# Low-rank products of two chunks at once, from the split inputs, in a gated slot attention block

## The chip, the cores and the metric

The kernel runs on one core of one Trainium2 chip. The metric is the device time of one execution in microseconds, lower is better. The engines are named as the profile names them: PE (TensorE; PEld is its loading of stationary operands), DVE (VectorE), ACT (ScalarE), POOL (GpSimd) and SP (SyncE, which issues most DMAs).

## The reference, cut to what matters

Input: 4 sequences of 512 rows of width 512, fp32. The block is gated slot attention with 16 heads, a residual and a layer norm, and then a linear layer with a residual and a second norm. The change touches the slot scores `s` only, which come from a product of rank 16:

```python
q = (hs @ Wq.T).reshape(B, T, H, DK)          # k, v, g alike
s = hs @ Ws1.T @ Ws2.T + bs2                  # Ws1 is 16 x 512, Ws2 is 1024 x 16
s = jnp.clip(s, -CLAMP, CLAMP)...
z = cumlogsumexp(s, axis=2); es = exp(s); enz = exp(-z)
A = mask(q k^T) * scale
ok = enz * (A es);  qv = softmax(ok)
W2 = mask((qv * enz) es^T);  o = W2 v
out = (rms_norm(o) * g_norm_weight * silu(g)) @ Wo.T
x = layernorm(x + out); x = layernorm(x + x @ (weight * scale).T + bias)
```

## The kernel before, in words

The 2048 rows are 16 chunks of 128 rows (4 sequences of 4 chunks); the 16 heads are 4 groups of 4. The kernel takes 64 steps: group by group, and in a group chunk by chunk. A step has the number i (1 to 64) and, in its sequence, the place c (0 to 3); so i = 1, 5, 9, 13 have c = 0, and every odd i has c = 0 or 2. The order of the instructions on each engine is written out by hand; semaphores tie the engines together.

Precision: a factor x is split as x_hi + x_lo, both fp32r (a form of fp32 that TensorE takes in one instruction for a product; plain fp32 takes two), and a product is hi·hi + hi·lo + lo·hi. The inputs of a chunk are loaded to `hs_raw`, rounded to `hs_hi` on ACT, and `hs_lo = hs_raw - hs_hi` is made on POOL. `hs_hi` and `hs_lo` hold pairs of chunks, so that one matmul can stream 256 columns.

On PE, step i does, in this order: the q projection of chunk i+2 (`project_q`: 24 matmuls of a 128x128 stationary operand and 256 columns, lines 958, 960, 961); the slot products `okT` (line 1092, and line 1096 if c is not 0), whose stationary operands have 64 columns, so that two heads lie side by side in the array; four transposes of the gated output of step i-1 (line 973, not in step 1); `low_rank` (lines 1004 to 1010, called in line 1104); the K projection of the next step (`project`, line 941, 12 matmuls of 512 columns); two transposes (line 1119) and the product of the low-rank result with `Ws2` (line 1128); the V projection; the output product of step i-1 (into `bank_a`); the W2 products (lines 1159, 1163, stationary operands of 64 rows); turned sums (line 986); the G projection; transposes of k (line 973); the products with v (1183), the states (1188, 1193) and the scores of the next step (line 999).

`low_rank` computes u = Ws1·hs for one chunk in plain fp32 from `hs_raw`, with `ws1_raw` (64 columns for each quarter of the depth: three copies of the 16 rows, and 16 of zeros) as stationary operand. Quarters 0 and 2 go to PSUM rows 0 to 63 and quarters 1 and 3 to rows 64 to 127. It runs for chunks 1 and 2 before the first step, and for chunk i+2 in each of the steps 1 to 14; groups 2 to 4 use the results again. ACT then copies the bank twice (`u_hi`: `u_rounded` and `u_scaled`, 128 columns), and DVE joins both (`u_lo`) into the columns of `u_all` that line 1128 uses as stationary operand. The bank region `u_acc` shares its place with `ok_acc` of line 1119, so PE waits there for `u_hi_made`. In steps 1 to 14 SP waits for `u_mm` before it loads the next chunk to `hs_raw`.

Before the first step ACT runs `exp_s(0, 1)`, two roundings of inputs (`hs_split`), the copy of v, and then waits for the first G projection. DVE runs `make_enz`, `make_gate`, `mask_a(1)` and the split of the rest of `ws2` (line 687), and then waits for the q projection of step 1.

Of the kernel before, what the change touches and what calls it, by code (L numbers as in the profile page):

```python
# [21 lines left out]
P = 128  # L22
# [6 lines left out]
CHUNKS = BATCH * CB  # L29
STEPS = GROUPS * CHUNKS  # L30
KT = D // P
# [23 lines left out]
def gated_slot_attention_block(nc, hs_cols, hs_rows, w_groups, ws1, small_in, ffn_w, ffn_scale, ffn_bias, out):  # L55
    with ExitStack() as ctx:
        def sb(name, cols, dt=F32):
            return ctx.enter_context(nc.sbuf_tensor(name, [P, cols], dt))
# [4 lines left out]
        def sem(name):  # L63
            return ctx.enter_context(nc.semaphore(name))
# [17 lines left out]
        minus_half = sb("minus_half", HG)  # L82
        ws1_raw = sb("ws1_raw", KT * 64)
        scale_row = sb("scale_row", D)
        u_rounded, u_scaled = sb("u_rounded", P, F32R), sb("u_scaled", P)
        u_all = sb("u_all", CHUNKS * P, F32R)


# [40 lines left out]
        bank_s, bank_o = bank_wo[:, 0:512], bank_wo[:, 512:1024]  # L129
        slots_acc = okT_acc = bank_wo[:, H:2 * H]  # L130
        ok_acc = bank_wo[:, 512:512 + H]
        u_acc = bank_wo[:, 512:512 + P]

        def w2_of(h):
            start = 512 * (h % 2) + P * (h // 2)
# [28 lines left out]
        STATS, MEAN_VAR, VAR_EPS, NEG_MEAN, RSTD, SHIFT, ROWS = range(7)  # L164
        norms = []
        for name in ("first", "second"):
            norms.append([[sb(f"{name}_{what}{s}", n) for s in range(LAST)] for what, n in
                          (("stats", 6), ("mean_var", 2), ("var_eps", 1), ("neg_mean", 1), ("rstd", 1), ("shift", 1))])


        const_in, ws1_in, ws2_in, scale_in = sem("const_in"), sem("ws1_in"), sem("ws2_in"), sem("scale_in")
# [6 lines left out]
        w_in = [sem(f"w_in{s}") for s in range(2)]  # L178
        halves_set, consts_made, ws2_made = sem("halves_set"), sem("consts_made"), sem("ws2_made")
        u_mm, u_hi_made, u_made = sem("u_mm"), sem("u_hi_made"), sem("u_made")  # L180
        hs_hi_made, hs_lo_made = sem("hs_hi_made"), sem("hs_lo_made")
        w_hi_made, w_lo_made, wk_lo_made, wo_hi_made, wo_lo_made = [
            sem(n) for n in ("w_hi_made", "w_lo_made", "wk_lo_made", "wo_hi_made", "wo_lo_made")]
# [75 lines left out]

        def tiles_of(ap):  # L260
            return ap.rearrange("p (k t) -> p k t", t=P)

        def hs_loaded(j):
            return 16 * ((j - 1) // 2 + 1)
# [36 lines left out]
        def _(sp):  # L301
# [45 lines left out]
            def step(u, g, b, c, last, left):  # L347
                if left == CB - 1:

                    sp.dma_start(w_raw[1][:, :], ffn_w).then_inc(w_in[1], 16)  # L350
                    sp.dma_start(scale_row[:, :], ffn_scale.partition_broadcast(P)).then_inc(scale_in, 16)
                if left == 1:
                    sp.wait_ge(wf_hi_made, 1)
                    sp.wait_ge(wf_lo_made, 1)
                    for j in range(LAST):
                        load_row(j, j)
                if not left:
                    sp.wait_ge(k_summed, STEPS)
                    sp.dma_start(bias_row[:, :], ffn_bias.partition_broadcast(P)).then_inc(bias_in, 16)
                i = done(u, c)  # L360
                if i + 4 <= STEPS:
                    sp.wait_ge(hs_hi_made, i + 2)
                    sp.wait_ge(hs_lo_made, i + 2)
                    if i + 2 <= CHUNKS:
                        sp.wait_ge(u_mm, i + 2)
                    load_hs(c % 2, (i + 3) % CHUNKS)
                if c == 0 and last:
                    load_w(WQ, g + 1)
                if c == 3 and last:
                    sp.wait_ge(wk_lo_made, g + 1)  # L370
                    load_w(WG, g + 1)
                if c == 1 and left >= CB:
                    sp.wait_ge(wo_hi_made, u + 1)
                    sp.wait_ge(wo_lo_made, u + 1)
                    if last:
                        load_w(WK, g + 1)
                    else:
                        load_w(WO, g)
                if c == 2 and last:
                    w_split(g * 4 + 1, g * 3 + 1)  # L380
                    load_w(WV, g + 1)

                stores = parts_of((c + 1) % 2, u * (CB // 2) + (c + 1) // 2)
                if stores > 0:
                    sp.wait_ge(stored[(c + 1) % 2], stores * 16)
                row = u * CB + c
                load_x((c + 1) % 2, hs_rows[row] if row < CHUNKS else x_dram[row + 1])
                if row:
                    sp.wait_ge(part_made, row)
                    sp.dma_start(x_dram[row + CHUNKS], part[c % 2][:, :]).then_inc(stored[c % 2], 16)  # L390
                if c == 3 and last:
                    w_split(g * 4 + 4, g * 3 + 3)
                    load_w(WO, g + 1)
# [104 lines left out]
        def _(act):  # L498
            def copy(dst, src, scale=1.0):
                return act.activation(dst, src, ACT.Copy, scale=scale)  # L500

            def u_hi(n):

                act.wait_ge(u_mm, n)
                if n > 1:
                    act.wait_ge(u_made, n - 1)
                act.activation(u_rounded[:, :], u_acc, ACT.Identity, bias=one_row).then_inc(u_hi_made, 1)
                copy(u_scaled[:, :], u_acc, u_of_own).then_inc(u_hi_made, 1)

            def ws2_hi(a, b):  # L510
                copy(ws2_low[:, a:b], ws2_raw[:, a:b]).then_inc(ws2_made, 1)
# [12 lines left out]
            def hs_split(j):  # L524
                act.wait_ge(hs_in[(j - 1) % 2], hs_loaded(j))
                copy(in_pair(hs_hi, j), tiles_of(hs_raw[(j - 1) % 2][:, :])).then_inc(hs_hi_made, 1)

            def exp_s(slot, n):

                act.wait_ge(s_clipped, n)  # L530
                act.activation(es[slot][:, :], s_clip[:, :], ACT.Exp).then_inc(es_made, 1)
                act.wait_ge(es_made, n)
                copy(es_hi[slot][:, :], es[slot][:, :]).then_inc(es_hi_made, 1)
# [37 lines left out]
            ws2_hi(0, H)  # L571
            first_hi(WG)
            exp_s(0, 1)
            hs_split(3)
            hs_split(4)
            from_bank(v[0][:, :], bank_qv[:, :], v_mm, 1, v_made)
# [20 lines left out]
            def tick(t, s, turn=True):  # L597
                j, slot, there = staged(t, s, 1)
                if there and turn:
                    turned_x1(j, slot)  # L600
                j, slot, there = staged(t, s, 0)
                if there:
                    rows(FIRST, j, slot, x_row[slot], x1[slot])
                j, slot, there = staged(t, s, 4)
                if there:
                    if not isinstance(j, int) or j >= LAST:
                        act.wait_ge(z_out[slot], (j - slot) * (16 // LAST))
                    rows(SECOND, j, slot, y_row[slot], z[slot])
                    act.wait_ge(norm_sems[SECOND][ROWS], j + 1)
                    act.dma_start(out[j], z[slot]).then_inc(z_out[slot], 16)  # L610

            def step(u, g, b, c, last, left):
# [4 lines left out]
                    hs_split(i + 3)  # L617
                if not left:
                    tick(1, 1)
                if i > 1:  # L620
                    from_bank(oT_hi, bank_t[:, :], oT_mm, i - 1, oT_hi_made)
                if not left:
                    tick(2, 2)
                if i + 2 <= CHUNKS:
                    u_hi(i + 2)
                if last and c == 1:
                    act.wait_ge(q_mm, i + 2)
                    w_split(WQ, next_raw_in(WQ, g))
# [46 lines left out]
        def _(dve):  # L675
            def minus_hi(dst, src, hi):
                return dve.tensor_tensor(dst, src, hi.bitcast(F32), ALU.subtract)  # L677

            def u_lo(n):

                dve.wait_ge(u_hi_made, 2 * n)
                dve.scalar_tensor_tensor(u_all[:, P * (n - 1):P * n], u_rounded[:, :].bitcast(F32), u_of_hi,
                                         u_scaled[:, :], ALU.mult, ALU.add).then_inc(u_made, 1)

            def ws2_lo(a, b, n):
                dve.wait_ge(ws2_made, n)
# [97 lines left out]
            make_enz(0, 1)  # L784
            make_gate(0, 1)
            mask_a(1)
            ws2_lo(H, GROUPS * H, 5)

            def scale_ffn():
# [54 lines left out]
            def step(u, g, b, c, last, left):  # L844
# [10 lines left out]
                    lo(oT_lo, bank_t[:, :], oT_hi, oT_hi_made, i - 1, oT_lo_made)  # L855
                if not left:
                    tick(2, 2)
                if i + 2 <= CHUNKS:
                    u_lo(i + 2)
                if last and c == 3:  # L860
                    w_split_half(WV, g * 4 + 3, 1)
                dve.wait_ge(ok_mm, i)
# [74 lines left out]
        def _(pe):  # L937
# [63 lines left out]
                mm.then_inc(a_mm, 1)  # L1001


            def low_rank(slot):


                for k in range(KT):
                    mm = pe.matmul(u_acc[64 * (k % 2):64 * (k % 2) + 64, :], ws1_raw[:, 64 * k:64 * k + 64],
                                   hs_raw[slot][:, P * k:P * k + P], start=k < 2, stop=k >= 2, skip_group_check=True)
                mm.then_inc(u_mm, 1)  # L1010

# [56 lines left out]
            def step(u, g, b, c, last, left):  # L1068
# [3 lines left out]
                if i + 2 <= STEPS:  # L1072
                    pair, _ = half_of(i + 2)
                    pe.wait_ge(hs_hi_made, 2 * pair + 2)
                    pe.wait_ge(hs_lo_made, 2 * pair + 2)
                    pe.wait_ge(v_made, i)
                    if last and c == 2:
                        w_ready(g * 4 + 1, g * 3 + 1)
                    for k in range(KT):
                        mm = project_q(i + 2, bank_qv, k)  # L1080
                    mm.then_inc(q_mm, 1)

                if not left:
                    pe.wait_ge(states_made, carried(u, c - 1))
# [15 lines left out]
                if i > 1:  # L1100
                    pe.wait_ge(o_norm_made, i - 1)
                    transposes(o_gated).then_inc(oT_mm, 1)
                if i + 2 <= CHUNKS:
                    low_rank(now)
                if not left:
                    pe.wait_ge(cumsT_made, 2 * i)
                    turn_x1(1, 1)
# [5 lines left out]
                    project(WK, bank_kg, n).then_inc(k_mm, 1)  # L1113

                pe.wait_ge(ok_scaled, i)
                if i + 2 <= CHUNKS:
                    pe.wait_ge(u_hi_made, 2 * (i + 2))
                for r in range(2):
                    mm = pe.transpose(ok_acc[:, P * r:P * r + P], okT[:, P * r:P * r + P], ident)
                mm.then_inc(ok_mm, 1)  # L1120
# [178 lines left out]
```

## Time and profile before

| | |
|---|---|
| median of 3 runs | 1460.3 us (1459.96 to 1460.4) |
| profiled execution, its own time | 1457.91 us |
| its span, first to last instruction | 1456.1 us |
| granted TensorE clock, mean | 0.996 |
| PE busy / weight loads busy | 1426.3 us (98%) / 1204.2 us (83%) |
| DVE, POOL, ACT busy | 951.5 us (65%), 521.1 us (36%), 491.3 us (34%) |
| DMA | 97.06 MB, 67 GB/s mean |

A row of the profile's timeline has the start in us from the span's start, the duration, the engine, the line, the operation, the tiles (out<-in), the array's rows*columns used, the shape and the number of instructions merged in it; in brackets how long the engine had been idle before and what ended that. Starts of matmuls and of weight loads are recorded. The ends of matmuls are modelled and overlap, so that spacing is read from starts. A plain fp32 matmul shows as two instructions.

### The profile page before, as it was taken

Reading aid. Unit: us, or ns where it says so; the run is one execution under the profiler, and the core shown is the slowest. Engines: PE = TensorE matmul, PEld = TensorE weight load, DVE = VectorE, ACT = ScalarE, POOL = GpSimd, SP = SyncE. Lnnn points to the kernel's source line nnn. Section 1 sums busy time; section 2 is a strip of 40 time slices with the busy share of each in tenths; the row PEclk is TensorE's granted clock in tenths of the full one; section 3 lists DMA queues with packets and bytes.
Section 4 is the critical chain, followed back from the end, with each engine's and each line's share of the span. In section 5 each row is a group of like instructions: output and inputs, shape, how many; then the busy total and the mean of one; then the engine's idle time right before and its main releaser. Section 6 shows DMA issues by size and latency. Waiting matters only on the chain.

```text
span 1456.1 us, 23764 instructions
## 1 busy us (share of the span) xinstructions
PE 1426.3 (98%) x9664; PEld 1204.2 (83%) x9664; DVE 951.5 (65%) x1635; ACT 491.3 (34%) x965; POOL 521.1 (36%) x440
## 2 busy tenths in 40 slices
PE   5999999999999999999999999999999999999988
PEld 4888888888888888888888888888888888888876
DVE  5756666566765666567765656657675666657677
ACT  4323223233322323223432322223432222323356
POOL 3322333334433333234533323334432333333255
PEclk9999999999999999999999999999999999999999
DMA  5210111113211201112211110222222021201223
GB/s 203 81 36 33 66 44 59 37 64 120 75 69 44 72 23 55 62 57 97 102 66 30 54 64 26 70 73 67 87 80 66 24 72 44 69 26 66 66 99 118
DMA packets 39562, 97.06 MB, mean 67 GB/s; under 512 B 4384, under 2 KB 4512, under 8 KB 35616
## 3 DMA queue, kind: packets, MB, share of 16 engines
q1 hardware_dynamic: 36864, 90.85, 18.7%
q10 hardware_dynamic: 2592, 4.72, 0.9%
q8 instruction: 76, 1.25, 0.4%
q14 instruction: 30, 0.25, 0.1%
HBM read 74.58 MB, written 20.97 MB: 66 GB/s over the span
## 4 chain that ended last, share of the span: by engine, by line
PE 85%; POOL 7%; DVE 3%; issue 2%; ACT 2%; DMA 0%; POOLq 0%; SPq 0%; ACTq 0%; DVEq 0%
PE bank_kg L941 25%; PE bank_qv L941 13%; PE bank_a L941 12%; PE bank_t L973 6%; POOL o_gated L463 5%; PE bank_wo L1183 4%; PE bank_e L986 3%; PE bank_wo L1159 3%; POOL rms L461 2%; PE bank_a L999 2%; PE bank_qv L958 2%; PE bank_qv L960 2%; PE bank_qv L961 2%; PE bank_c L1188 2%; DVE sum_sq L907 2%
## 5 line engine op out<-in xcount | busy, mean ns | idle before, releaser
L461 POOL TENSOR_TENSOR rms<-var,minus_half 128x4 f32<-128x4 f32 x64 | 65.1, 1017 | 537.3 <-DVE var L910 537.3
L941 PE MATMUL bank_kg<-w_hi,hs_hi 128*128 128x512 f32 x512 | 207.9, 406 | 2.0 <-DVE w_lo L677 1.9
L941 PE MATMUL bank_kg<-w_hi,hs_lo 128*128 128x512 f32 x512 | 202.7, 396 | 0.0
L941 PE MATMUL bank_kg<-w_lo,hs_hi 128*128 128x512 f32 x512 | 201.9, 394 | 0.0
L941 PE MATMUL bank_a<-wo_hi,oT 128*128 128x512 f32 x512 | 174.6, 402 | 0.0
L958 PE MATMUL bank_qv<-hs_hi,w_hi 128*128 128x256 f32 x504 | 146.5, 291 | 9.0 <-DVE w_lo L677 9.0
L758 DVE RECIPROCAL enzT<-cumsT 128x256 f32<-128x256 f32 x64 | 112.2, 1752 | 63.8 <-ACT cumsT L551 51.7
L429 POOL TENSOR_TENSOR k_rot<-rope_a,rope_b 128x512 f32<-128x512 f32 x64 | 82.7, 1292 | 183.4 <-DVE rope_b L706 183.4
L960 PE MATMUL bank_qv<-hs_lo,w_hi 128*128 128x256 f32 x504 | 141.1, 280 | 0.0
L961 PE MATMUL bank_qv<-hs_hi,w_lo 128*128 128x256 f32 x504 | 141.0, 280 | 0.0
L424 POOL TENSOR_TENSOR qT<-rope_a,rope_b 128x512 f32<-128x512 f32 x64 | 82.7, 1292 | 160.7 <-DVE rope_b L718 160.7
L500 ACT ACTIVATE oT<-bank_t 128x512 fp32r<-128x512 f32 x63 | 37.6, 598 | 279.9 <-PE bank_t L973 279.9
L941 PEld LDWEIGHTS bank_kg<-w_hi,hs_lo 128*128 128x128 f32 x512 | 96.1, 188 | 23.1
L941 PEld LDWEIGHTS bank_kg<-w_hi,hs_hi 128*128 128x128 f32 x512 | 96.2, 188 | 22.4 <-issue 3.9
L941 PEld LDWEIGHTS bank_a<-wo_hi,oT 128*128 128x128 f32 x512 | 96.2, 188 | 18.6
L941 PEld LDWEIGHTS bank_kg<-w_lo,hs_hi 128*128 128x128 f32 x512 | 96.3, 188 | 17.6
L941 PE MATMUL bank_qv<-w_hi,hs_hi 128*128 128x512 f32 x256 | 102.7, 401 | 2.8 <-DVE w_lo L677 2.6
L895 DVE TENSOR_TENSOR part<-bank_a,part 128x512 f32<-128x512 f32 x63 | 43.4, 689 | 91.7 <-PE bank_a L941 91.7
L958 PEld LDWEIGHTS bank_qv<-hs_hi,w_hi 128*128 128x128 f32 x504 | 95.2, 189 | 9.0 <-issue 9.0
L941 PE MATMUL bank_qv<-w_lo,hs_hi 128*128 128x512 f32 x256 | 102.2, 399 | 0.0
L941 PE MATMUL bank_qv<-w_hi,hs_lo 128*128 128x512 f32 x256 | 102.1, 399 | 0.0
L418 POOL TENSOR_TENSOR hs_lo<-hs_raw,hs_hi 128x512 fp32r<-128x512 f32 x64 | 97.4, 1523 | 12.3 <-ACT hs_hi L500 12.3
(172 smaller groups left out, 3225.3 us busy)
## 6 DMA issues: line engine op xcount, KB each, us to landing
w_raw<-w_groups SPq DMA_DIRECT2D x28, 1024.0 KB, 5.0
hs_raw<-hs_cols SPq DMA_DIRECT2D x64, 256.0 KB, 2.8
x_scratch<-part SPq DMA_DIRECT2D x64, 256.0 KB, 2.0
part<-x_scratch SPq DMA_DIRECT2D x48, 256.0 KB, 2.8
part<-hs_rows SPq DMA_DIRECT2D x16, 256.0 KB, 3.0
w_raw<-x_scratch SPq DMA_DIRECT2D x16, 256.0 KB, 3.1
w_raw<-w_groups SPq DMA_DIRECT2D x14, 256.0 KB, 6.1
out<-gate ACTq DMA_DIRECT2D x8, 256.0 KB, 2.1
```

Of the source, the lines that this page charges most:

```text
L418: pool.tensor_tensor(in_pair(hs_lo, j), tiles_of(hs_raw[(j - 1) % 2][:, :]), in_pair(hs_hi, j).bitcast(F32), ALU.subtract).then_inc(hs_lo_ ...
L424: pool.tensor_tensor(qT[pair % 2][:, F * half:F * half + F], rope_a[:, :], rope_b[:, :], ALU.add).then_inc(q_summed, 1)
L429: pool.tensor_tensor(k_rot[slot][:, :], rope_a[:, :], rope_b[:, :], ALU.add).then_inc(k_summed, 1)
L461: pool.tensor_tensor(rms[:, :], var[:, :], minus_half[:, :], ALU.pow).then_inc(rms_made, 1)
L463: pool.tensor_tensor(per_head(o_gated[:, :]), per_head(o_gated[:, :]), over_columns(rms[:, :], DV), ALU.mult).then_inc(o_norm_made, 1)
L758: dve.reciprocal(enzT[:, :], cumsT[slot][:, :])
L941: mm = pe.matmul(dst, x, y, start=start and n == 0, stop=stop and n == 2, **kw)
L958: pe.matmul(out_cols, w_hi[WQ][:, w_cols], hi, start=k == 0 and x == 0, stop=False, skip_group_check=True)
L960: pe.matmul(out_cols, w_hi[WQ][:, w_cols], lo, start=False, stop=False, skip_group_check=True)
L961: mm = pe.matmul(out_cols, w_lo[WQ][:, w_cols], hi, start=False, stop=k == KT - 1, skip_group_check=True)
L973: mm = pe.transpose(bank_t[:, P * h:P * h + P], src[:, P * h:P * h + P], ident)
L1183: mm = pe.matmul(o_of(h), masked[:, head], v[now][:, head], start=False, stop=True, skip_group_check=True)
```

## The change

The low-rank products move to the odd steps i = 1, 3, ..., 13, and one call computes two chunks (i+2 and i+3). `ws1` is split once before the first step, on ACT (behind `exp_s(0, 1)`) and DVE (behind `mask_a(1)`), into `ws1_split`: for each quarter 64 columns of hi, and behind them 64 columns of lo. `low_rank_pair` takes, for each of the four quarters, one matmul with all 128 columns as stationary operand (hi in PSUM rows 0 to 63, lo in rows 64 to 127) and 256 columns of `hs_hi`, and one with the 64 hi columns and 256 columns of `hs_lo`, into rows 0 to 63. The call stands right behind `project_q`, ahead of the slot products, and not behind the transposes. The calls of `low_rank` before the first step stay. The copies of ACT and the joining on DVE handle 256 columns at once, in the odd steps, and ACT does them ahead of `from_bank(oT_hi)`. SP no longer waits for `u_mm`. The small tiles of the two norms are cut from four tiles of 12 columns for each norm.

```diff
+        ws1_split = sb("ws1_split", KT * P, F32R)
+        u_rounded, u_scaled = sb("u_rounded", 2 * P, F32R), sb("u_scaled", 2 * P)
-        u_acc = bank_wo[:, 512:512 + P]
+        u_acc = bank_wo[:, 512:512 + 2 * P]
+        def has_low_rank(i):
+            return i % 2 == 1 and i + 3 <= CHUNKS
@@ sync
-                    if i + 2 <= CHUNKS:
-                        sp.wait_ge(u_mm, i + 2)
@@ scalar
+            copy(ws1_of(0), ws1_tiles()).then_inc(ws1_hi_made, 1)
...
+                if has_low_rank(i):
+                    u_hi(i + 3, 2)
                 if i > 1:
                     from_bank(oT_hi, bank_t[:, :], oT_mm, i - 1, oT_hi_made)
-                if i + 2 <= CHUNKS:
-                    u_hi(i + 2)
@@ vector
+            dve.wait_ge(ws1_hi_made, 1)
+            minus_hi(ws1_of(1), ws1_tiles(), ws1_of(0)).then_inc(ws1_lo_made, 1)
...
-                if i + 2 <= CHUNKS:
-                    u_lo(i + 2)
+                if has_low_rank(i):
+                    u_lo(i + 3, 2)
@@ tensor
+            def low_rank_pair(n):
+                pair, _ = half_of(n)
+                for k in range(KT):
+                    hi, lo = cols((hs_hi[pair % 2], hs_lo[pair % 2]), 2 * P * k, 2 * P)
+                    pe.matmul(u_acc, ws1_split[:, P * k:P * k + P], hi, start=k == 0, stop=False,
+                              skip_group_check=True)
+                    mm = pe.matmul(u_acc[0:64, :], ws1_split[:, P * k:P * k + 64], lo, start=False,
+                                   stop=k == KT - 1, skip_group_check=True)
+                mm.then_inc(u_mm, 2)
...
                     mm.then_inc(q_mm, 1)
+                if has_low_rank(i):
+                    pe.wait_ge(ws1_lo_made, 1)
+                    if i > 1:
+                        pe.wait_ge(o_gated_made, i - 1)
+                    low_rank_pair(i + 2)
...
-                if i + 2 <= CHUNKS:
-                    low_rank(now)
...
-                if i + 2 <= CHUNKS:
-                    pe.wait_ge(u_hi_made, 2 * (i + 2))
+                if has_low_rank(i):
+                    pe.wait_ge(u_hi_made, 2 * (i + 3))
```

## Rows read from the trace of the kernel before

**Rows 1.** Page, parts 1 and 4: busy time, and the chain that ended last.

```profile
PE 1426.3 (98%) x9664; PEld 1204.2 (83%) x9664; DVE 951.5 (65%) x1635; ACT 491.3 (34%) x965; POOL 521.1 (36%) x440
PE 85%; POOL 7%; DVE 3%; issue 2%; ACT 2%; DMA 0%; POOLq 0%; SPq 0%; ACTq 0%; DVEq 0%
```

**Rows 2.** Timeline, PE: first q matmul of steps 2, 15, 18 and 31.

```profile
56.18 0.36 PE L958 MATMUL bank_qv<-hs_hi,w_hi 128*128 128x256 f32 x1
...
342.86 0.36 PE L958 MATMUL bank_qv<-hs_hi,w_hi 128*128 128x256 f32 x1
...
406.12 0.36 PE L958 MATMUL bank_qv<-hs_hi,w_hi 128*128 128x256 f32 x1
...
682.74 0.36 PE L958 MATMUL bank_qv<-hs_hi,w_hi 128*128 128x256 f32 x1
```

**Rows 3.** Timeline, PE, step 3: end of the q projection to the K projection.

```profile
79.31 0.28 PE L958 MATMUL bank_qv<-hs_hi,w_hi 128*128 128x256 f32 x1
...
81.66 0.28 PE L961 MATMUL bank_qv<-hs_hi,w_lo 128*128 128x256 f32 x1
81.87 0.66 PE L1092 MATMUL bank_wo<-masked,es 128*64 128x128 f32 x8
82.36 0.61 PE L1096 MATMUL bank_wo<-qT,states 128*64 128x128 f32 x8
82.90 0.66 PE L973 MATMUL bank_t<-small_ops,o_gated 128*128 128x128 f32 x4
83.48 0.66 PE L1008 MATMUL bank_wo<-hs_raw,ws_raw 128*64 128x128 f32 x8
84.07 0.50 PE L941 MATMUL bank_kg<-w_hi,hs_hi 128*128 128x512 f32 x1
```

**Rows 4.** Timeline, weight loads (PEld), step 3.

```profile
81.55 0.19 PEld L961 LDWEIGHTS bank_qv<-hs_hi,w_lo 128*128 128x128 f32 x1
81.87 0.42 PEld L1092 LDWEIGHTS bank_wo<-masked,es 128*64 128x64 f32 x8
...
83.48 0.42 PEld L1008 LDWEIGHTS bank_wo<-hs_raw,ws_raw 128*64 128x64 f32 x8 [0.17 <-issue]
```

**Rows 5.** Timeline, PE, step 3: four fp32r matmuls behind operands of 64 rows.

```profile
94.27 0.39 PE L986 MATMUL bank_e<-ident_keep,es_hi 128*128 128x256 f32 x1
94.50 0.28 PE L986 MATMUL bank_e<-ident_keep,es_lo 128*128 128x256 f32 x1
```

**Rows 6.** Timeline, weight loads, step 1: both 64-column groups in a row.

```profile
40.39 0.41 PEld L1092 LDWEIGHTS bank_wo<-masked,es 128*64 128x64 f32 x8
40.77 0.47 PEld L1008 LDWEIGHTS bank_wo<-hs_raw,ws_raw 128*64 128x64 f32 x8
41.41 0.19 PEld L941 LDWEIGHTS bank_kg<-w_hi,hs_hi 128*128 128x128 f32 x1 [0.17 <-issue]
```

**Rows 7.** Timeline, weight loads, step 5 (c = 0), then step 3 (c = 2).

```profile
126.14 0.42 PEld L973 LDWEIGHTS bank_t<-small_ops,o_gated 128*128 128x128 f32 x4 [0.29 <-POOL o_gated L463]
...
82.89 0.42 PEld L973 LDWEIGHTS bank_t<-small_ops,o_gated 128*128 128x128 f32 x4 [0.17 <-issue]
```

**Rows 8.** Timeline, DVE, ACT and POOL, step 3.

```profile
84.17 0.42 DVE L853 SCALAR_TENSOR_TENSOR okT<-bank_wo,enzT 128x256 f32<-128x256 f32 x1
...
87.39 0.42 DVE L863 TENSOR_REDUCE ok_max<-bank_wo 128x4 f32<-128x256 f32 x1 [1.72 <-PE bank_wo L1119]
...
83.59 0.60 ACT L500 ACTIVATE oT<-bank_t 128x512 fp32r<-128x512 f32 x1 [4.92 <-PE bank_t L973]
...
78.89 1.03 POOL L461 TENSOR_TENSOR rms<-var,minus_half 128x4 f32<-128x4 f32 x1 [8.28 <-DVE var L910]
```

**Rows 9.** Timeline, ACT and DVE, before and in step 1.

```profile
30.16 0.42 ACT L500 ACTIVATE es_hi<-es 128x256 fp32r<-128x256 f32 x1
...
34.77 0.60 ACT L578 ACTIVATE gate<-bank_kg 128x512 f32<-128x512 f32 x1 [2.67 <-PE bank_kg L941]
...
40.57 0.69 DVE L715 TENSOR_TENSOR rope_a<-bank_qv,small_ops 128x512 f32<-128x512 f32 x1 [0.80 <-PE bank_qv L961]
```

More of the change, by code:

```diff
@@ L84, in gated_slot_attention_block @@
         scale_row = sb("scale_row", D)
-        u_rounded, u_scaled = sb("u_rounded", P, F32R), sb("u_scaled", P)
+        ws1_split = sb("ws1_split", KT * P, F32R)
+        u_rounded, u_scaled = sb("u_rounded", 2 * P, F32R), sb("u_scaled", 2 * P)
         u_all = sb("u_all", CHUNKS * P, F32R)
@@ L166, in gated_slot_attention_block @@
         for name in ("first", "second"):
-            norms.append([[sb(f"{name}_{what}{s}", n) for s in range(LAST)] for what, n in
-                          (("stats", 6), ("mean_var", 2), ("var_eps", 1), ("neg_mean", 1), ("rstd", 1), ("shift", 1))])
+            four = [sb(f"{name}_norm{s}", 12) for s in range(LAST)]
+            norms.append([[t[:, a:z] for t in four] for a, z in ((0, 6), (6, 8), (8, 9), (9, 10), (10, 11), (11, 12))])
         const_in, ws1_in, ws2_in, scale_in = sem("const_in"), sem("ws1_in"), sem("ws2_in"), sem("scale_in")
@@ L180, in gated_slot_attention_block @@
         u_mm, u_hi_made, u_made = sem("u_mm"), sem("u_hi_made"), sem("u_made")
+        ws1_hi_made, ws1_lo_made = sem("ws1_hi_made"), sem("ws1_lo_made")
         hs_hi_made, hs_lo_made = sem("hs_hi_made"), sem("hs_lo_made")
@@ L261, in tiles_of, with ws1_of, ws1_tiles @@
             return ap.rearrange("p (k t) -> p k t", t=P)
+        def ws1_of(which):
+            return ws1_split[:, :].rearrange("p (k e x) -> p k e x", e=2, x=64)[:, :, which, :]
+        def ws1_tiles():
+            return ws1_raw[:, :].rearrange("p (k x) -> p k x", x=64)
+        def has_low_rank(i):
+            return i % 2 == 1 and i + 3 <= CHUNKS
         def hs_loaded(j):
@@ L500, in copy, with u_hi @@
                 return act.activation(dst, src, ACT.Copy, scale=scale)
-            def u_hi(n):
+            def u_hi(n, chunks=1):
                 act.wait_ge(u_mm, n)
[L505 to L508, printed above, removed]
+                if n > chunks:
+                    act.wait_ge(u_made, n - chunks)
+                cols = slice(0, P * chunks)
+                act.activation(u_rounded[:, cols], u_acc[:, cols], ACT.Identity, bias=one_row
+                               ).then_inc(u_hi_made, chunks)
+                copy(u_scaled[:, cols], u_acc[:, cols], u_of_own).then_inc(u_hi_made, chunks)
             def ws2_hi(a, b):
@@ L677, in minus_hi, with u_lo @@
                 return dve.tensor_tensor(dst, src, hi.bitcast(F32), ALU.subtract)
-            def u_lo(n):
+            def u_lo(n, chunks=1):
                 dve.wait_ge(u_hi_made, 2 * n)
-                dve.scalar_tensor_tensor(u_all[:, P * (n - 1):P * n], u_rounded[:, :].bitcast(F32), u_of_hi,
-                                         u_scaled[:, :], ALU.mult, ALU.add).then_inc(u_made, 1)
+                cols = slice(0, P * chunks)
+                dve.scalar_tensor_tensor(u_all[:, P * (n - chunks):P * n], u_rounded[:, cols].bitcast(F32), u_of_hi,
+                                         u_scaled[:, cols], ALU.mult, ALU.add).then_inc(u_made, chunks)
             def ws2_lo(a, b, n):
@@ L1001, in scores @@
                 mm.then_inc(a_mm, 1)
+            def low_rank_pair(n):
[7 more added lines that the diff above has]
+                mm.then_inc(u_mm, 2)
             def low_rank(slot):
                 for k in range(KT):
-                    mm = pe.matmul(u_acc[64 * (k % 2):64 * (k % 2) + 64, :], ws1_raw[:, 64 * k:64 * k + 64],
+                    mm = pe.matmul(u_acc[64 * (k % 2):64 * (k % 2) + 64, 0:P], ws1_raw[:, 64 * k:64 * k + 64],
                                    hs_raw[slot][:, P * k:P * k + P], start=k < 2, stop=k >= 2, skip_group_check=True)
```

## The prediction

> **What bounds the kernel now.** I read the page first: PE is busy 98% of the span and holds 85% of the chain that ended last, while DVE stands at 65% and ACT and POOL near 35% [rows 1]. So nearly each microsecond put on PE's queue in a step moves the end, and the other engines count only where PE waits for them. Busy time says nothing about what a call costs, since modelled ends overlap; I go by starts. The next view is the timeline of PE, for the starts of steps: with `low_rank` in each of them, the 13 steps from step 2 to step 15 take 342.86 - 56.18 = 286.68 us; the 13 steps from 18 to 31, which have the same places in their sequences and no `low_rank`, take 682.74 - 406.12 = 276.62 us [rows 2]. The difference, 10.06 us or 0.774 us for a call, is what the old form costs in full, its side effects included.
>
> The third view is one step closely, PE beside its weight loads. Inside a group, the load of the next stationary operand starts when the matmul before it starts (the load of line 961 at 81.55, as the matmul ahead of it starts), and matmuls of 256 columns start (81.66 - 79.31)/20 = 0.1175 us apart [rows 3, 4]. When the stationary operand's shape changes, it isn't so: the first load of 64 columns behind the q projection starts at 81.87, 0.21 us behind the start of the last matmul at 81.66 [rows 3, 4]. The array is emptied first, and the load lies open. It isn't a semaphore: line 1008 waits for none, and its load too comes behind 0.17 us of idle time [rows 4]. In the other direction, 64 to 128 columns, it is the same (83.48 to 84.07 for eight short instructions, with idle time ahead of the next load in step 1 too) [rows 3, 6]. It isn't the data type either: line 1092 and line 1008, both of 64 columns, follow each other with no idle time [rows 6]. The reader is to see here that PE pays for each change between 128*128 and 128*64, and the new call changes between them in each quarter.
>
> **What goes.** Thirteen calls in steps 2 to 14 give back 10.06 us [rows 2]. The call of step 1 stands between the slot products (64 columns too) and the K projection, so no change of shape goes with it. A group of eight such instructions takes 0.49 us with its open load (82.36 - 81.87), and that load is 0.05 us, as line 1008 with one takes 0.59 us to the next load and line 1096 without one 0.54 us [rows 3]. That leaves 0.44 us. Together 10.50 us.
>
> **What comes.** Seven calls (i = 1, 3, ..., 13) of eight matmuls with 256 columns each. No fp32r matmul with 64 stationary columns is in this trace, so I build it from the nearest rows. Streaming: 8 x 0.1175 = 0.94 us. Four changes from hi|lo (128 columns) to hi (64): each replaces a spacing of 0.1175 by 0.21 of emptying and 0.05 of open load, 0.14 more; together 0.57. Three changes back: 0.21 again, and an open load of 128 columns, which is 94.50 - 94.27 - 0.1175 = 0.11 us [rows 5]; 0.20 more each, together 0.61. The first matmul follows the q projection in the same shape, at no charge. The last has 64 columns, as has line 1092, so the change that stood ahead of line 1092 goes: -0.14. The sum is 1.98 us a call, 13.8 us for seven. The bounds: with all inner loads hidden it is 0.80 us a call (rival b), and less is excluded, since 2048 columns have to stream; if the next load had to wait for the recorded end of the matmul ahead (0.28 us behind its start, [rows 3]) and not 0.21, the seven changes would add 0.07 each, 2.47 us a call. I take 1.98, since it goes by the rows of real changes.
>
> Of two rules of the Trainium skill that bear on this, one speaks for the change and one against. "TensorE: Matmul & The Clock Gate", section "Step-by-step: what each phase is for", lets PE pull a weight load ahead of running matmuls if the row groups differ or it goes to the background buffer; by it the seven calls would cost 5.6 us. "TensorEngine Tiling (Array Packing)", section "Key Properties", says that changing the tiling mode, and not just the tile, drains TensorE; it gives no price, and by it the sum is the one above. The gap of 0.21 us at the shape change [rows 3] agrees with the second.
>
> **What hides.** In the steps with c = 0 (5, 9 and 13) PE waits for POOL's `o_gated` ahead of the transposes: 0.29 us idle against 0.17 us in step 3 [rows 7]. The new call ahead of it covers the difference, 0.12 us, three times: -0.36 us. In steps with c = 1 PE waits likewise, but those are even and keep it.
>
> The slot products end 1.98 us later against the q projection. In step 3 DVE starts `okT` at 84.17 with no idle time ahead of it, so DVE is what is late there; now it starts at about 84.9; it is needed by line 1119, which itself comes 1.98 - 0.77 = 1.2 us later, and DVE idles 1.72 us ahead of `ok_max` today [rows 8]. Cost nothing; without that cover it would be 0.7 us a call. The joining in `u_lo` grows to 256 columns (about 0.42 us, as `okT`) and lies in the same idle time. On ACT the two copies now stand ahead of `oT_hi`; ACT was idle for 4.92 us there and the copies (2 x 0.42) are over at about 84.9, before the transposes that `oT_hi` needs (82.90 + 1.98 + 0.58 = 85.5) [rows 3, 8]. Nothing. PE's wait for `o_gated_made` is for a product that DVE makes ahead of `var`, which released POOL at 78.89, 2.9 us before the call can start [rows 8]; queued behind it would be all of PE's step, but it is over. With c = 0 POOL ends last, at 126.14, and its two operations of about 1 us begin behind `var`, so DVE was done by 124.1, over 1 us before the call. And line 1119's wait for `u_hi_made` comes over 3 us after the copies. SP loads inputs earlier and has one wait less: nothing, PE never waits for those loads in the loop.
>
> Before the first step ACT gets a copy of 256 columns, 0.42 us as `es_hi`; it then idles 2.67 us for the first G projection, and the input roundings that come 0.42 us later are needed at 37.4. DVE gets a subtraction of the same size ahead of 0.80 us of idle time [rows 9]. Both hidden; bare they would cost 0.42 each. The merged tiles of the norms change no instruction.
>
> **Sum.** 13.8 - 10.50 - 0.36 = +2.9 us on the profiled execution's own 1457.91 us (span 1456.1 and 1.8 around it), 1460.8. That execution lies 2.4 us under the median of 1460.3, so the forecast for the median is 1463.2 us.
>
> **Rivals.** (a) Likeliest, 0.77: the array is emptied at each of the seven inner changes; 1463.2, by the bounds of rounding in the rows (0.01 us on each of 49 changes) and small waits 1462.2 to 1464.4. For it: each change of shape that I read, in both directions and for both types. Against: no row has it between two matmuls of one accumulation.
>
> (b) The other side, 0.09: inside the call the loads run ahead, since hi and lo are one tile, one type and one PSUM region. Then a call is nine spacings less the 0.26 us that line 1092 no longer pays: 9 x 0.1175 - 0.26 = 0.80 us, 5.6 us for seven, and 5.6 - 10.50 - 0.36 = -5.3 us: 1455.0. It decides as soon as a change costs less than (10.86 - 5.6)/49 = 0.11 us; rows show 0.14 and 0.20.
>
> (c) 0.08: a 64-column fp32r matmul streams at the pace of the plain fp32 ones. Those take (0.49 - 0.05)/4 = 0.11 us for 128 columns [rows 3], so 0.22 for 256 and not 0.11; 28 of them add 3.1 us: 1466.3. For it only that no row shows the form; against it, that 128-column fp32r is at full pace.
>
> (d) 0.06: what I set to nothing isn't, by some tenths of a microsecond a call on DVE or ACT, or a gain I overlooked; 1461 to 1468.
>
> **Numbers.** The bound of what a measurement of this kernel can tell from no change is 0.2%, 2.9 us, and (a) lies just at it, with some 0.3 us open either way by the rounding of the starts; I split its 0.77 into 0.36 above and 0.41 within. Slower by over 0.2%: 0.36 + 0.08 + 0.03 = 0.47. Within: 0.41 + 0.02 = 0.43. Faster: 0.09 + 0.01 = 0.10. The range is 1461.0 to 1466.0, which holds (a) and parts of (c) and (d), and leaves out (b).
>
> **What would show it.** In the changed profile: the steps without a call (even, 2 to 14) take what steps 18 and 20 take now, 0.77 us less than before. In odd steps, from the last load of the q projection on, eight loads with idle time ahead of each but the first; 2.05 us from the last q matmul's start to the last of the pair; no idle time ahead of line 1092. Steps with c = 2 are 1.98 - 0.77 = 1.2 us longer, those with c = 0 1.1 us. PE's wait for `o_gated` is gone with c = 0. Loads at 0.1175 us from each other without idle would prove (b); a lo matmul that holds the next load 0.32 us off would prove (c). A start of step 2 that moves by more than 1.98 - 0.44 = 1.5 us would show the work before the first step to be bare.

## The result, and the profile after

The changed kernel takes 1455.04 us (median of 7 runs, 1454.44 to 1457.31) against 1460.22 us before (7 runs); the ratio is 0.997, 95% interval 0.996 to 0.9981. Timed again beside the experiments it was 1455.9 us, 0.9975 (0.9965 to 0.9984). It is faster by about 0.3%; the forecast was 1463.2 us, with 1461 to 1466 as its range. The forecast was wrong, in its sign too.

Busy time says as little as it did before; this is its row on the page of the changed kernel:

```profile
PE 1422.1 (98%) x9608; PEld 1203.6 (83%) x9608; DVE 953.3 (66%) x1629; ACT 488.7 (34%) x952; POOL 520.2 (36%) x440
```

The starts of steps say where the time came from. In the changed kernel's timeline of PE, the first q matmul of step 2 and of step 15:

```profile
57.45 0.36 PE L975 MATMUL bank_qv<-hs_hi,w_hi 128*128 128x256 f32 x1
...
339.38 0.36 PE L975 MATMUL bank_qv<-hs_hi,w_hi 128*128 128x256 f32 x1
```

That is 281.93 us for the same 13 steps that took 286.68 [rows 2]: -4.75. Step 1 is 0.52 us longer (19.30 against 18.78), and from step 1 to step 62 the loop is 1299.09 us against 1303.24, -4.15. The two profiled executions as a whole differ by 3.03 us only, because the changed one entered step 1 0.75 us later and took 0.4 us more from step 62 to its end. Neither belongs to the change. Over the twelve traces of this case the part behind step 62 takes 115.4 to 115.8 us in six and 117.0 to 117.5 in the other six, whatever the kernel; the start of step 1 is told under the split below.

Now the call itself, in step 3: first the matmuls, then the weight loads [rows 3 and 4 show the same stretch before].

```profile
82.16 0.28 PE L978 MATMUL bank_qv<-hs_hi,w_lo 128*128 128x256 f32 x1
82.28 0.28 PE L1027 MATMUL bank_wo<-hs_hi,ws_split 128*128 128x256 f32 x1
82.40 0.28 PE L1029 MATMUL bank_wo<-hs_lo,ws_split 128*64 128x256 f32 x1
82.52 0.29 PE L1027 MATMUL bank_wo<-hs_hi,ws_split 128*128 128x256 f32 x1
...
83.12 0.28 PE L1029 MATMUL bank_wo<-hs_lo,ws_split 128*64 128x256 f32 x1
83.33 0.66 PE L1126 MATMUL bank_wo<-masked,es 128*64 128x128 f32 x8
```

```profile
82.16 0.19 PEld L1027 LDWEIGHTS bank_wo<-hs_hi,ws_split 128*128 128x128 f32 x1
82.28 0.14 PEld L1029 LDWEIGHTS bank_wo<-hs_lo,ws_split 128*64 128x64 f32 x1
82.40 0.19 PEld L1027 LDWEIGHTS bank_wo<-hs_hi,ws_split 128*128 128x128 f32 x1
...
83.00 0.14 PEld L1029 LDWEIGHTS bank_wo<-hs_lo,ws_split 128*64 128x64 f32 x1
83.33 0.42 PEld L1126 LDWEIGHTS bank_wo<-masked,es 128*64 128x64 f32 x8 [0.19 <-issue]
84.35 0.42 PEld L990 LDWEIGHTS bank_t<-small_ops,o_gated 128*128 128x128 f32 x4 [0.17 <-issue]
```

The width goes 128, 64, 128, 64, and each load starts with the matmul ahead of it, 0.12 us apart, with no idle time. The one emptied array is where nobody changes the width: from the last lo matmul (64 columns, fp32r) to the slot products (64 columns, plain fp32), 0.21 us. From the last q matmul's start (82.16) to the first slot product's (83.33) it is 1.17 us, and it was 0.21 [rows 3], so the call adds 1.17 - 0.21 = 0.96 us ahead of the slot products.

### The profile page after: what moved, and what is told of

Same layout as the page of the kernel before. It is cut to its first block, busy times and chain, and to the rows that moved or that the text cites. A ratio compares the mean times of both kernels' runs of the same rounds, so it can differ in the third digit from the quotient of the medians.

```text
span 1453.1 us, 23632 instructions
## 1 busy us (share of the span) xinstructions
PE 1422.1 (98%) x9608; PEld 1203.6 (83%) x9608; DVE 953.3 (66%) x1629; ACT 488.7 (34%) x952; POOL 520.2 (36%) x440
## 4 chain that ended last, share of the span: by engine, by line
PE 87%; POOL 6%; DVE 3%; issue 2%; ACT 1%; DMA 1%; POOLq 0%; SPq 0%; DVEq 0%; ACTq 0%
PE bank_kg L958 25%; PE bank_qv L958 13%; PE bank_a L958 12%; PE bank_t L990 6%; POOL o_gated L474 4%; PE bank_wo L1215 4%; PE bank_a L1016 3%; PE bank_e L1003 3%; PE bank_wo L1191 3%; PE bank_qv L975 3%; PE bank_qv L977 3%; PE bank_qv L978 3%; POOL rms L472 2%; PE bank_c L1220 2%; PE bank_wo L1126 2%
```

## The experiments

| kernel | median, us | ratio to before (95%) | loop, step 1 to 62, us |
|---|---|---|---|
| before | 1460.2 | | 1303.24 |
| changed | 1455.0 | 0.9970 (0.9960 to 0.9981) | 1299.09 |
| changed, timed again | 1455.9 | 0.9975 (0.9965 to 0.9984) | 1299.20 |
| changed, lo in plain fp32, 64 columns | 1471.85 | 1.0084 (1.0067 to 1.0100) | 1315.10 |
| changed, lo in plain fp32, 128 columns | 1463.9 (1 run) | | 1307.80 |
| changed, lo into another bank | 1456.3 (1 run) | | 1299.11 |
| changed, one chunk a call | 1457.5 | 0.9987 (0.9977 to 0.9996) | 1300.90 |
| changed, call behind the transposes | 1454.6 | 0.9971 (0.9962 to 0.9980) | 1299.37 |
| before, with the split of ws1 | 1460.2 | 1.0005 (0.9996 to 1.0014) | 1303.28 |
| before, low_rank beside the slot products | 1454.6 | 0.9963 (0.9950 to 0.9977) | 1297.94 |
| changed, states moved | 1438.7 | 0.9863 (0.9848 to 0.9878) | 1280.95 |
| before, low_rank and states moved | 1436.6 | 0.9845 (0.9831 to 0.9858) | 1281.35 |

Each ratio is to the kernel before as timed beside that kernel; its medians there were 1459.5 to 1460.2 us. The changed kernel's two medians differ by 0.9 us and its single runs by up to 4.4 us, while the loop is the same within 0.11 us in its two traces. So what is worth a microsecond or two is read from the loop's length.

**What empties the array: the width, the type, or something of the call?** First the lo matmuls in plain fp32, nothing else changed:

```diff
-                    mm = pe.matmul(u_acc[0:64, :], ws1_split[:, P * k:P * k + 64], lo, start=False,
-                                   stop=k == KT - 1, skip_group_check=True)
+                    mm = pe.matmul(u_acc[0:64, :], ws1_split[:, P * k:P * k + 64].bitcast(F32), lo.bitcast(F32),
+                                   start=False, stop=k == KT - 1, skip_group_check=True)
```

> The changed kernel with its 64-column (lo) matmuls in plain fp32 instead of fp32r; same operands, same place, same array position. Theory T1 (what empties the array is a change between a plain fp32 operand of 64 columns and a full one; an fp32r operand of 64 columns is handled as a full one): idle time and an open load at all seven inner changes, none ahead of the slot products; a call takes 0.96 us (measured now) + 4 x 0.31 for the two passes of plain fp32 + 1.03 for the changes = about 3.2 us, so 7 x 2.3 = +16 us against the changed kernel, about 1471 us. Theory T2 (inside one accumulation into one PSUM region the array isn't emptied) and theory T3 (it is emptied only if the other 64 columns of the array are used as well): 0.96 + 1.25 = 2.2 us a call, +8.7 us, about 1464 us, and no idle time between the loads.

Its weight loads in step 3, from the first hi to the second lo, and the end of the call:

```profile
83.87 0.19 PEld L1027 LDWEIGHTS bank_wo<-hs_hi,ws_split 128*128 128x128 f32 x1
84.19 0.19 PEld L1029 LDWEIGHTS bank_wo<-hs_lo,ws_split 128*64 128x64 f32 x2
84.77 0.19 PEld L1027 LDWEIGHTS bank_wo<-hs_hi,ws_split 128*128 128x128 f32 x1 [0.39 <-issue]
85.08 0.19 PEld L1029 LDWEIGHTS bank_wo<-hs_lo,ws_split 128*64 128x64 f32 x2
...
86.86 0.13 PEld L1029 LDWEIGHTS bank_wo<-hs_lo,ws_split 128*64 128x64 f32 x1
86.88 0.13 PEld L1126 LDWEIGHTS bank_wo<-masked,es 128*64 128x64 f32 x1
```

The loads lie open now (84.19, 84.77, 85.08), and the slot products' first load no longer waits: it starts 0.02 us behind the first load of the last lo matmul. The loop is 16.0 us longer than the changed kernel's, 2.29 us a call, as T1 had it. T2 and T3 fall: the call is one accumulation in one region as before, and no narrow matmul of the call uses the other 64 columns.

The control has the same type and the full width: `ws1_split[:, P * k:P * k + P].bitcast(F32)` into all of `u_acc`.

> Control for the kernel before it: lo matmuls in plain fp32, but with all 128 columns (this adds the product lo x lo to u). No width changes, only the type does. All theories: no idle time ahead of any load of the call, 2.2 us a call, 1.25 us more than the changed kernel's 0.96. If idle time shows here, it is the type alone that empties the array and T1 is wrong in its form.

```profile
82.59 0.31 PEld L1029 LDWEIGHTS bank_wo<-hs_lo,ws_split 128*128 128x128 f32 x2
82.92 0.19 PEld L1027 LDWEIGHTS bank_wo<-hs_hi,ws_split 128*128 128x128 f32 x1
83.14 0.30 PEld L1029 LDWEIGHTS bank_wo<-hs_lo,ws_split 128*128 128x128 f32 x2
```

No idle time, although the type changes at each step; the loop is 8.7 us longer, 1.24 us a call. So the type alone does nothing, and by the changed kernel the width alone does nothing in fp32r. Within plain fp32 the width alone is enough: of the state products shown further down, those of 64 columns are followed by scores of 128 columns with an idle time of 0.17 us, and all of them are plain. What makes PE wait is a change between a narrow plain fp32 operand and one of another kind. The difference of the two kernels, (16.0 - 8.7)/7 = 1.04 us a call, is what the changes of kind cost, and the prediction's price for them was 0.57 + 0.61 - 0.14 = 1.04 us. The loads show one trip to narrow and back by itself: a quarter of the call takes 0.89 us with 64 columns (84.19 to 85.08) and 0.55 with 128 (82.59 to 83.14), 0.34 more. The prices were right, for a case that the change doesn't contain. Both operands changed their type in these two kernels; which of the two counts wasn't separated.

> The changed kernel with its 64-column fp32r matmuls written to another PSUM bank as an accumulation of their own (their part is missing from u). T1 and T3: a call stays at 0.96 us, starts 0.12 us apart, no idle time. T2: the array is emptied at each of the seven inner changes, 0.96 + 4 x 0.14 + 3 x 0.20 = 2.1 us a call.

The edit writes lo to `bank_wo[0:64, 0:2 * P]` with `start=k == 0`, so its part is missing from u. Its loads:

```profile
82.09 0.19 PEld L1027 LDWEIGHTS bank_wo<-hs_hi,ws_split 128*128 128x128 f32 x1
82.21 0.14 PEld L1029 LDWEIGHTS bank_wo<-hs_lo,ws_split 128*64 128x64 f32 x1
82.33 0.19 PEld L1027 LDWEIGHTS bank_wo<-hs_hi,ws_split 128*128 128x128 f32 x1
```

The same as in the changed kernel, and the loop within 0.02 us of it. T2 falls a second time: the loads run ahead across two banks and two accumulations as well.

**Pairing, place and split.**

> The changed kernel with one chunk a call: fp32r, hi|lo operand, the new place, but in each of the steps 1 to 14 and with 128 columns streamed instead of 256. It tells the pairing from the type. If a matmul of 128 columns takes half of the 256-column one (0.06 us), 14 calls cost what 7 do and the time is the changed kernel's. If the 128-column load sets the pace (0.11 us, as plain fp32 pieces with 128 columns have), a call is 0.9 us and the time 7 x 0.85 = 6 us more, about that of the kernel before. If fp32r is slow for few columns (0.21 us, plain fp32's two passes), a call is 1.7 us and the time 17 us more, 1472 us.

The edit: `has_low_rank` is `i + 2 <= CHUNKS`, and `chunk_tile(n, k)` takes the place of the pair's 256 columns.

```profile
81.63 0.22 PE L1026 MATMUL bank_wo<-hs_hi,ws_split 128*128 128x128 f32 x1
81.69 0.23 PE L1028 MATMUL bank_wo<-hs_lo,ws_split 128*64 128x128 f32 x1
81.75 0.27 PE L1026 MATMUL bank_wo<-hs_hi,ws_split 128*128 128x128 f32 x1
81.86 0.22 PE L1028 MATMUL bank_wo<-hs_lo,ws_split 128*64 128x128 f32 x1
```

None of the three cases: after the first, starts are 0.06 and 0.11 us apart in turn, 0.06 from lo to hi and 0.11 from hi to lo. The weight loads go at the same steps: the next one starts 0.11 us behind a load of 128 columns and 0.06 behind one of 64. A call adds 0.63 us, and the loop is 1.8 us longer than with pairs. So pairing is worth 1.8 us of the 4.15. The rest isn't cheaper streaming, for the old call streams in 0.44 us; it is that this call makes no trip of its own, which the old one paid with 0.33 us, and that it covers waits for POOL.

The call at the old place (`low_rank_pair` and its copies behind the transposes and `oT_hi`):

> The changed kernel with the call of low_rank_pair behind the transposes of the gated output, where low_rank stood. A call keeps its 0.96 us by T1 (its neighbours there, transposes and K projection, are of the full kind). It no longer covers the wait for POOL in the steps 5, 9 and 13, 3 x 0.12: +0.35 us, about the changed kernel's time. Rival: the place was what made the call cheap (it stood behind fp32r matmuls of the same stream); then the call gets an emptied array on entry and on exit, 0.4 us more each, +3 us.

The loop is 0.28 us longer, as the cover of POOL's wait is lost (0.29 us idle ahead of the transposes in the steps 5, 9 and 13, 0.17 in the changed kernel), and the call stays cheap. The rival falls: the place isn't what makes it cheap.

> The kernel before, with only the split of ws1 added on ACT and DVE (its result isn't used). Hidden, as the prediction had it: the time before, 1460 us, and the start of step 1 behind the same chain of weight splits. Rival: it is bare, 0.4 us on each of two engines, and the 0.76 us by which step 1 began later in the changed kernel's profile is its cost.

The edit adds `ws1_split`, its two semaphores, and the two instructions that make it. The split is hidden: loop and median stay. What differs from run to run stands ahead of it. DVE's last four weight splits before the first step begin at another time in each execution, and step 1 follows at a fixed distance. The row of the kernel before, then the two of the changed one, then that of the split alone:

```profile
29.60 4.12 DVE L677 TENSOR_TENSOR w_lo<-w_raw,w_hi 128x512 fp32r<-128x512 f32 x4
```

```profile
30.34 4.13 DVE L691 TENSOR_TENSOR w_lo<-w_raw,w_hi 128x512 fp32r<-128x512 f32 x4
...
38.15 0.36 PE L975 MATMUL bank_qv<-hs_hi,w_hi 128*128 128x256 f32 x1
```

```profile
32.24 4.12 DVE L686 TENSOR_TENSOR w_lo<-w_raw,w_hi 128x512 fp32r<-128x512 f32 x4
```

From there to step 1 it is 7.80 us before (step 1 at 37.40) and 7.81 after; with the split alone it is 7.80 (step 1 at 40.04). And the kernel with one chunk a call, which has the split too, begins step 1 at 37.30, earlier than the kernel before. The 0.75 us is no cost of the change. Why the work ahead varies (step 1 begins at 37.3 to 38.3 in eleven traces and at 40.04 in this one) wasn't tried.

**What the theory is good for.** If the cost of the old call was partly its two changes of kind, the old call needs neither fp32r nor pairs, but a neighbour of its own kind:

```diff
                 mm.then_inc(okT_mm, 1)
+                if i + 2 <= CHUNKS:
+                    low_rank(now)

                 if i > 1:
                     pe.wait_ge(o_norm_made, i - 1)
                     transposes(o_gated).then_inc(oT_mm, 1)
-                if i + 2 <= CHUNKS:
-                    low_rank(now)
```

ACT's two copies go ahead of `oT_hi` as well.

> The kernel before, with the old plain fp32 low_rank (one chunk, 64 columns) moved from behind the transposes to right behind the slot products, which are of the same kind, and its two copies on ACT ahead of oT_hi. Nothing else of the change is in it. T1: the moved call adds no change of kind, so it costs its 0.44 us of streaming and not 0.77: 13 x 0.33 = -4.3 us, and up to 3 x 0.12 + 4 x 0.15 = 0.9 us more where it now covers PE's wait for POOL: 1455 us, as fast as the changed kernel, without fp32r and without pairing. Rival: what the change gained is the fp32r form (one pass in place of two) and the pairing; then this kernel stays within 1 us of the time before, 1460 us.

Weight loads, step 3:

```profile
82.29 0.47 PEld L1096 LDWEIGHTS bank_wo<-qT,states 128*64 128x64 f32 x8
82.73 0.47 PEld L1008 LDWEIGHTS bank_wo<-hs_raw,ws_raw 128*64 128x64 f32 x8
83.37 0.42 PEld L973 LDWEIGHTS bank_t<-small_ops,o_gated 128*128 128x128 f32 x4 [0.17 <-issue]
```

No idle time stands ahead of the low-rank loads (82.73) now. A step with c = 2 or 3 is 0.34 us shorter, the two changes of kind; with c = 0 and 1 the call covers the wait for POOL besides. The loop is 5.30 us shorter than before, against 5.2 in the sum of the expectation: as fast as the whole change, by its loop 1.15 us faster. The rival falls.

Steps with states make another pair of changes, at their end, for the second half of the states (plain, 64 columns). Moved to the next step, ahead of the slot products, on top of the changed kernel:

```diff
+                if c and left:
+                    pe.wait_ge(states_made, 2 * carried(u, c - 1) - 1)
+                    s2_products(nxt)
                 pe.wait_ge(a_masked, i)
...
+                if c and left:
+                    from_bank(s2, s2_acc, states_mm, 2 * carried(u, c - 1), states_made)
...
-                    from_bank(states[:, :], bank_c[:, :], states_mm, carried(u, c), states_made)
...
+                        from_bank(s1, s1_acc, states_mm, 2 * carried(u, c) - 1, states_made)
```

> The changed kernel with the products for the second half of the states (plain fp32, 64 columns) moved from the end of steps c = 0, 1, 2 to the next step, right ahead of the slot products (same kind), with its copy on ACT. That takes two changes of kind out of 47 steps. T1 prices them, from the starts in the changed kernel's trace: 0.20 + 0.05 on the way in and 0.20 + 0.11 on the way out, less the spacings that take their place, about 0.40 us. In steps with c = 1 PE waits for POOL's gated output anyway, so nothing is gained there; with c = 2 and 3 POOL is 1.87 us early: 31 x 0.40 = -12 us against the changed kernel, about 1443 us. Rival: the price of a change is a matter of those instructions and not of the change (the loads of 64 columns at the start of a group are slow wherever they stand), then the time stays at 1455 us; or ACT's two copies in place of one make PE wait, then it is slower.

The end of step 2 in the changed kernel (weight loads), and then in this one, with the start of its slot products:

```profile
76.82 0.97 PEld L1220 LDWEIGHTS bank_c<-es,k_rot 128*128 128x128 f32 x8
77.86 0.42 PEld L1225 LDWEIGHTS bank_c<-v,es 128*64 128x64 f32 x8
78.45 0.97 PEld L1016 LDWEIGHTS bank_a<-qT,kT 128*128 128x128 f32 x8 [0.17 <-issue]
```

```profile
76.50 0.97 PEld L1235 LDWEIGHTS bank_c<-es,k_rot 128*128 128x128 f32 x8
77.39 0.97 PEld L1022 LDWEIGHTS bank_a<-qT,kT 128*128 128x128 f32 x8
...
82.15 0.42 PEld L1106 LDWEIGHTS bank_c<-v,es 128*64 128x64 f32 x8 [0.19 <-issue]
82.53 0.47 PEld L1140 LDWEIGHTS bank_wo<-masked,es 128*64 128x64 f32 x8
```

From the first state load to the scores it was 1.63 us and is 0.89; of the 0.74, 0.44 is the streaming that now stands elsewhere, and 0.30 are the two changes. The loop is 18.1 us shorter, more than the 12 expected, though the price was too high (0.30 for 0.40). The 46 trips of the loop are worth 13.8 us, since those that the expectation gave up to the wait for POOL are gained too. On top, that wait shrinks in the steps with c = 1, from 0.33 us of idle time to 0.17 or 0.23, 1.9 us in all: the scores come earlier, so does DVE's `wo_lo` behind them (2.34 us), and POOL's scaling of the output, which takes 1.04 us alone, takes 2.52 us beside `wo_lo` and not 3.02.

A further 1.4 us isn't shown to come from the edit. In 14 of the 61 steps of this execution the q matmuls start 0.1133 us apart; they do in at most one step of any other trace, and 0.1175 is the rule. The second and the last of the 24 in step 3, in this kernel and then in the changed one:

```profile
78.51 0.28 PE L983 MATMUL bank_qv<-hs_lo,w_hi 128*128 128x256 f32 x1
...
81.01 0.28 PE L984 MATMUL bank_qv<-hs_hi,w_lo 128*128 128x256 f32 x1
```

```profile
79.57 0.28 PE L977 MATMUL bank_qv<-hs_lo,w_hi 128*128 128x256 f32 x1
...
82.16 0.28 PE L978 MATMUL bank_qv<-hs_hi,w_lo 128*128 128x256 f32 x1
```

The same 22 spacings take 2.50 us and 2.59 us, both at a granted clock of 1.00, the 2.4 GHz level. What decides between them is open. The last microsecond of the 18.1 lies mostly in the steps 16, 32 and 48, and its cause wasn't looked for.

> The kernel just described, with the second half of the states moved beside the slot products too. T1: both gains add up, 47 x 0.39 = 18 us for the states (as measured on the changed kernel) and 4.3 to 5.2 us for low_rank: 1437 to 1438 us, level with or just under the changed kernel with the states moved (1438.7 us). Rival: the three plain groups in a row (states, slot products, low rank) put the slot products' result and the gated output late for DVE and ACT; then less than 20 us of the 22 are left.

1436.6 us, 1.55% under the kernel before and the lowest median of all, without fp32r or pairing in the low-rank product. By the loop it is level with the kernel ahead of it (1281.35 against 1280.95 us). The loop is 21.9 us shorter than before, where 5.3 + 18.1 would be 23.4. Most of the 1.5 us is the faster pace of the q matmuls, 1.4 us, which this execution doesn't have in any step; the wait for POOL in the steps 2, 6, 10 and 14, which both edits shorten, is there only once. So the two gains add up within some tenths of a microsecond.

## Why the prediction was wrong

The step that failed is "What comes", in the term of the changes of kind: "each replaces a spacing of 0.1175 by 0.21 of emptying and 0.05 of open load", four times, and three times 0.20 on the way back. The runs show 0 for all seven. The kernel with the same matmuls in plain fp32 pays for them, so the price was right and the condition was wrong: narrow alone doesn't empty the array, narrow and plain does. With it fell the credit of 0.14 us for the slot products, which keep their emptied array: a call adds 0.96 us (8 x 0.12) and not 1.98. Seven times the 1.02 us between them is 7.1 us, and the forecast's +2.9 less 7.1 is -4.2, where the loop shows -4.15.

The fault goes back to a sentence of the first part: "It isn't the data type either: line 1092 and line 1008, both of 64 columns, follow each other with no idle time." Both are plain fp32. Those rows show that nothing happens between two equals; no row had a narrow fp32r operand, the one thing that the change brings. All the 64-column rows were plain fp32, so width and type stood together in each of them, and the rows could not tell which of the two counted. The prediction named the gap ("no fp32r matmul with 64 stationary columns is in this trace") and filled it from rows that shared the width, at 0.77, leaving 0.09 to the case that came true. What it said for rival (a), that each change of shape shows it "for both types", holds for the full side only; each narrow operand in those rows was plain.

Of the two rules cited, the one of "TensorEngine Tiling (Array Packing)", section "Key Properties" of the Trainium skill (a change of tiling mode drains TensorE), agrees with all runs, if the mode isn't read off the number of columns: the 64-column fp32r matmuls change places with full ones without a gap in each kernel that has them, and the plain ones do not. The rows give the same 64 columns for both, so the trace doesn't show where the difference is made.

The other steps, one by one. The even steps give back 0.78 us each, with 0.77 forecast (22.69 to 21.91 for step 2). Step 1 grows by 0.96 - 0.44 = 0.52, as measured. The cover of POOL's wait with c = 0 is there: steps 3 and 5 would both change by 0.96 - 0.78 = 0.18 us, and step 3 does, but step 5 changes by 0.04. DVE, ACT and the copies stay hidden. The split before step 1 is hidden. Rival (b) had the loads running ahead inside the call, and of its three reasons (one tile, one type, one PSUM region) the region doesn't matter. That its 1455.0 us meets the median is partly luck: it took the credit for line 1092 as well (0.80 us a call for 0.96), which is 1.1 us too much in seven calls, and what varies before step 1 and behind step 62 is large enough to hide that.

## What to carry to other kernels

Before a price is taken from a nearby row, list in what the row and the new instruction differ, and look for a row that separates them; where none does, the two cases are near even, and the chances should say so. On TensorE, group narrow plain fp32 products with each other: each trip from full operands to narrow ones and back cost 0.30 to 0.34 us in three different places here, and moving two groups was worth 22 us of 1460 without changing any arithmetic. A narrow fp32r operand makes no such trip.

## What the runs showed of the hardware

- A stationary operand of 64 columns in fp32r changes places with one of 128 at 0.12 us a matmul of 256 columns, as if both were full. In plain fp32 the next load comes late at each change and lies open, 0.34 us for a trip there and back.
- "Emptying" is a name for what the rows show: the next load doesn't start with the matmul ahead. It starts 0.09 us after the time at which the stream's pace would have brought the next matmul: 0.15 us behind the last start where the pace is 0.06 (fp32r, 128 columns, one chunk a call), 0.20 where it is 0.11 (plain, 128 columns), 0.21 where it is 0.12 (fp32r, 256 columns), 0.31 where it is 0.21 (a pass of plain fp32, 256 columns), and 0.32 where it is 0.23 (fp32r, 512 columns, ahead of line 1159). So 0.21 us, which the prediction took for the emptying as such, holds behind 256 columns of fp32r.
- Between a narrow fp32r and a narrow plain fp32 matmul of 64 columns the load is late too (0.21 us behind the start); between full ones of both types it isn't.
- Streaming 128 columns in fp32r, the weight loads set the pace: 0.11 us behind one of 128 columns, 0.06 behind one of 64. Eight such matmuls add 0.63 us, where eight of 256 columns add 0.96.
- A stream of the same fp32r matmuls of 256 columns goes at 0.1175 us or, in a few whole steps, at 0.1133 us, both at a granted clock of 1.00; the cause is open.
- Whether two narrow fp32r operands side by side would stream together wasn't tried.
